# One tile of 128 token rows in eight through products with the whole memory table, and a listed order of work on four engines

## The diff under test

Of every eight tiles one, the dense tile, is worked without gathers. All 16384 down rows are multiplied with the tile's queries (`d_x`, 2 halves of 16 chunks of 4 products), the gelu is taken of all the dots (`d_gelu`, kept in `gs`), a weight for each table row and token is built by products of one-hot matrices, eight tokens at a time (`d_spots`, `d_w`), the two are multiplied (`d_weigh`), and the result is multiplied with all up rows (`d_o`, `d_add`). The down rows are turned once at the start (`table_turns`, 32 chunks, between the pieces of the first stages) and written to DRAM; chunks of both tables are then loaded again in every turn of eight tiles. To make room on the chip many buffers share space, and the expert weights are loaded again for each expert through two buffers; the experts keep one PSUM bank and the dense tile has the other (until the last three steps). Each engine follows a list of pieces written out for a turn of four groups, five turns, with a first and a last part; the dense pieces stand between the others.

```diff
+TURNS = GROUPS // 4
+HALF = EXP // 2
+CH = 4
+NCH = HALF // CH
+ROUND = 8
...
-EO = 4
+EO = 2
...
+        gs = sb("gs", [128, HALF, 128])
+        tb = sb("tb", [128, 4, CH, D])
+        hot1 = sb("hot1", [128, 2, ROUND // 2, EXP])
+        hot2 = sb("hot2", [128, 2, ROUND // 2, 2, HALF])
+        pick = sb("pick", [128, 3, HEADS * TOPK])
+        cols = sb("cols", [128, 2, 64])
+        own = sb("own", [128, 2, 64])
+        qd = sb("qd", [D, 128])
+        wk = gs[:].rearrange("p i n -> p (i n)")[:, 0:(E - 2) * 2 * HID].rearrange("p (e h) -> p e h", e=E - 2)
...
+        wk = gs[:].rearrange("p i n -> p (i n)")[:, 0:(E - 2) * 2 * HID].rearrange("p (e h) -> p e h", e=E - 2)
+        turned = nc.dram_tensor("turned", [2 * NCH * D, CH * EXP], F32, kind="Internal").ap()
...
+            def up_rows(R, half, c):
+                i = half * HALF + c * CH
+                sp.dma_start(tb[:, c % 4, :, :], table.rearrange("(a b) w -> a b w", b=EXP)[:, i:i + CH, D:ROW]).then_inc(d_tab[c % 4], 16)
+            def down_rows(half, c):
+                i = half * NCH + c
+                sp.dma_start(tb[:, c % 4, :, :].rearrange("p a d -> p (a d)"), turned[i * D:i * D + D, :]).then_inc(d_tab[c % 4], 16)
+            def feed(R, half, lo, hi):
+                for c in range(lo, hi):
+                    if R < 0:
+                        continue
+                    sp.wait_ge(d_used, chunk(R, half, NCH + c) + 1)
+                    if c + 4 < NCH:
+                        up_rows(R, half, c + 4)
+                    elif not (half == 1 and R == TURNS - 1):
+                        down_rows(1 - half, c + 4 - NCH)
...
+            gather(0, 0, 2, N, True)
+            gather(1, 1, 0, 128, False)
+            gather(2, 2, 1, 128, False)
+            for R in range(TURNS):
+                gather(R * 7 + 3, R * 8 + 3, 2, 128, False)
+                gather(R * 7 + 4, R * 8 + 4, 0, 128, False)
+                gather(R * 7 + 5, R * 8 + 6, 1, 128, False)
+                gather(R * 7 + 6, R * 8 + 7, 0, 128, False)
+                gather(R * 7 + 7, R * 8 + 8, 1, 128, False)
+                gather(R * 7 + 8, R * 8 + 9, 0, 128, False)
+                gather(R * 7 + 9, R * 8 + 10, 1, 128, False)
...
+            def expert_pe(g, nb, i, both):
                 n = nb * N
+                what, e, half = uses[i]
                 x = z3t[:, 0:nb, :].rearrange("p b n -> p (b n)")
-                for i, (what, e, half) in uses_between(lo, hi):
-                    if not (first(g) and i < 2):
-                        pe.wait_ge(x_out, g * USES + (i - 1))
...
+            def table_turns(lo, hi):
+                for c in range(lo, hi):
+                    pe.wait_ge(rows_in[c % 8], c // 8 * 16 + 16)
+                    if c >= 2:
+                        pe.wait_ge(rows_out, c - 1)
+                    for q in range(CH):
+                        ins = pe.transpose(X[c % 2][:, q * EXP:q * EXP + EXP], gs[:, 4 * (c % 8) + q, :], ident[:])
+                    ins.then_inc(rows_ps, 1)
+            def d_turn(R):
+                pe.wait_ge(d_pick, R + 1)
+                pe.wait_ge(d_act, R * 33 + NCH)
+                for odd in range(2):
+                    r = slice(odd * 64, odd * 64 + 64)
+                    for q in range(3):
+                        ins = mm(X[1][r, q * 64:q * 64 + 64], pick[:, q, :],
+                                 ident[:].rearrange("p (m o) -> p o m", o=2)[:, odd, :], start=True, stop=True)
+                ins.then_inc(d_ps, 1)
+            def d_x(R, half, lo, hi):
+                for c in range(lo, hi):
+                    if R < 0:
+                        continue
+                    if c == 0 and half == 0:
+                        pe.wait_ge(t_qrep, R * 8 + 5)
+                        if first(R):
+                            pe.wait_ge(rows_out, 2 * NCH)
+                        else:
+                            pe.wait_ge(d_dve, R * 34)
+                    elif c == 0:
+                        pe.wait_ge(d_dve, R * 34 + 17)
                     else:
-                        pe.wait_ge(x_out, g * USES + (place["hidden", e, 1] + 1))
-                        for m in range(HB):
-                            ins = mm(X[i % 2][:, 0:n], w2_s[:, e, m, :], ht[:, e % 2, m, 0:n], start=(m == 0), stop=(m == HB - 1))
-                    ins.then_inc(x_ps, 1)
+                        pe.wait_ge(d_act, R * 33 + half * 17 + c)
+                    pe.wait_ge(d_tab[c % 4], loads(R, half, c))
+                    for q in range(CH):
+                        ins = mm(X[1][:, q * 128:q * 128 + 128], tb[:, c % 4, q, :], qd[:], start=True, stop=True)
+                    ins.then_inc(d_used, 1)
+            def d_w(R, half, lo, hi):
+                for r in range(lo, hi):
+                    if R < 0:
+                        continue
+                    pe.wait_ge(d_hot, R * 32 + half * 16 + r + 1)
+                    if r == 0:
+                        pe.wait_ge(d_act, R * 33 + 17 + half * 16)
+                    else:
+                        pe.wait_ge(d_dve, R * 34 + half * 17 + r)
+                    o = X[1][:, :].rearrange("p (i n) -> p n i", n=ROUND)
+                    for p in range(ROUND // 2):
+                        ins = mm(o[:, 2 * p:2 * p + 2, :], hot1[:, r % 2, p, :], hot2[:, r % 2, p, :, :], start=True, stop=True)
+                    ins.then_inc(d_ps, 1)
+            def d_o(R, half, lo, hi):
+                for c in range(lo, hi):
+                    if R < 0:
+                        continue
+                    if c == 0:
+                        pe.wait_ge(d_dve, R * 34 + half * 17 + 16)
+                    pe.wait_ge(d_tab[c % 4], loads(R, half, NCH + c))
+                    for q in range(CH):
+                        i = c * CH + q
+                        ins = mm(X[1][:, 0:D], gs[:, i, :], tb[:, c % 4, q, :], start=(i == 0), stop=(i == HALF - 1))
+                    ins.then_inc(d_used, 1)
...
+                d_x(R, 0, 9, 10)
+                early_scores(d, 2, 3)
+                per_batch(d, l_weighted, 1)
+                early_scores(d, 3, 4)
+                per_batch(d, l_scores, 2)
+                expert(d, 13)
+                sums(d, 6)
+                d_x(R, 0, 10, 11)
+                expert(d, 14)
+                per_batch(d, l_weighted, 2)
+                d_x(R, 0, 11, 12)
+                expert(d, 15)
+                per_batch(d, l_out, 0)
+                per_batch(d, l_out, 1)
+                per_batch(d, l_out, 2)
...
+            def d_turn(R):
+                act.wait_ge(d_ps, R * 33 + 1)
+                copy(own[0:64, 0, :], X[1][0:64, 128:192])
+                copy(own[64:128, 1, :], X[1][64:128, 128:192])
+                copy(cols[:].rearrange("p q m -> p (q m)"), X[1][:, 0:128]).then_inc(d_act, 1)
+            def d_gelu(R, half, lo, hi):
+                for c in range(lo, hi):
+                    if R < 0:
+                        continue
+                    act.wait_ge(d_used, chunk(R, half, c) + 1)
+                    act.activation(gs[:, c * CH:c * CH + CH, :].rearrange("p a n -> p (a n)"), X[1][:, :], ACT.Gelu_apprx_tanh)\
+                        .then_inc(d_act, 1)
+                    i = half * NCH + c + 4
+                    if c + 4 < NCH:
+                        act.dma_start(tb[:, c % 4, :, :].rearrange("p a d -> p (a d)"), turned[i * D:i * D + D, :]).then_inc(d_tab[c % 4], 16)
+                    else:
+                        i = half * HALF + (c + 4 - NCH) * CH
+                        act.dma_start(tb[:, c % 4, :, :], table.rearrange("(a b) w -> a b w", b=EXP)[:, i:i + CH, D:ROW])\
+                            .then_inc(d_tab[c % 4], 16)
...
+                if not (isinstance(g, int) and g >= 4 * TURNS - 1):
+                    f = (e + 2) % E
+                    act.dma_start(w1_b[:, e % 2, :], w1[:, f * HID:f * HID + HID]).then_inc(w_in[e % 2], 16)
+                    act.dma_start(w2_b[:, e % 2, :, :].rearrange("p m d -> p (m d)"), w2[:, f * HID:f * HID + HID]).then_inc(w_in[e % 2], 16)
...
+            def d_spots(R, half, r):
+                if R < 0:
+                    return
+                m = slice(r * ROUND // 2, r * ROUND // 2 + ROUND // 2)
+                shape1, shape2, both = [128, ROUND // 2, EXP], [128, ROUND // 2, HALF], [128, ROUND // 2, 2, HALF]
+                eq = found[:].rearrange("p a b -> p (a b)").rearrange("p (m i) -> p m i", i=HALF)
+                if r == 0:
+                    dve.wait_ge(d_act, R * 33 + 17)
+                if not (r == 0 and half == 0 and first(R)):
+                    dve.wait_ge(d_hot, R * 32 + half * 16 + r)
+                tt(eq, iota[:, half * HALF:half * HALF + HALF].unsqueeze(1).to_broadcast(shape2),
+                   cols[:, 1, m].unsqueeze(2).to_broadcast(shape2), ALU.is_equal).then_inc(d_eq, 1)
+                tt(hot1[:, r % 2, :, :], iota.unsqueeze(1).to_broadcast(shape1),
```

(225 more changed lines are left out.)

3547 lines of the change are left out of this document (3053 added, 494 removed).

## What the kernel has to compute

```python
def _L0_ffn_ref(queries, Wq, bq, keys, w_down_embed, w_up_embed):
    H, E, K = (8, 128, 8)
    q_tok = queries.reshape(-1, D)                       # D = 128
    qh = (q_tok @ Wq.T + bq).reshape(-1, H, 2, HALF)
    sub_scores = jnp.einsum('nhcf,hcef->nhce', qh, keys)
    s, idx = jax.lax.top_k(sub_scores, K)
    all_scores = (s[:, :, 0, :, None] + s[:, :, 1, None, :]).reshape(-1, H, K * K)
    all_idx = (idx[:, :, 0, :, None] * E + idx[:, :, 1, None, :]).reshape(-1, H, K * K)
    best_s, best_pos = jax.lax.top_k(all_scores, K)
    indices = jnp.take_along_axis(all_idx, best_pos, axis=-1)
    w_down = w_down_embed[indices]                       # 16384 rows of 128
    w_up = w_up_embed[indices]
    x = jnp.einsum('nd,nhkd->nhk', q_tok, w_down)
    x = jax.nn.gelu(x)
    vals = x * jax.nn.softmax(best_s, axis=-1)
    out = jnp.einsum('nhk,nhkd->nd', vals, w_up)
    return out.reshape(N, T, D)
...
h = _L0_tok_ref(x, L0_tok_weight, L0_tok_bias)           # (64, 85, 128)
h = h + _L0_attn_ref(_layernorm(h), L0_attn_W_v, L0_attn_W_theta)
h = h + _L0_ffn_ref(_layernorm(h), ...)                  # product-key memory, above
h = h + _L1_attn_ref(_layernorm(h), ...)                 # causal linear attention, 8 heads of 64
h = h + _L1_ffn_ref(_layernorm(h), ...)                  # 8 experts 128 -> 512 -> 128, exact gelu, 2 gates kept
```

## Baseline

| what | value |
|---|---|
| median of 3 runs | 3657.52 us (3656.79 to 3664.5) |
| the profiled execution's own time | 3658.49 us |
| its span in the profile | 3656.8 us |
| PE busy / PEld busy | 2703.2 us (74%) / 1689.9 us (46%) |
| DVE busy | 2132.5 us (58%) |
| ACT busy | 1982.7 us (54%) |
| POOL busy | 2633.2 us (72%) |
| mean granted TensorE clock | 0.804 of full speed |
| moved by DMA | 380.09 MB, 104 GB/s |
| chain that ended last | POOL 60%, issue 20%, PE 12%, ACT 3%, DVE 3% |

### Profiler output for the unedited kernel

How to read it: one execution, slowest core, us unless ns; L and a number is a source line. 1 busy time by engine, 2 the same in 40 slices (tenths; PEclk the granted TensorE clock), 3 DMA queues, 4 the chain that set the end, 5 groups by cost and what they waited for, 6 DMA issues and landing times.

```text
span 3656.8 us, 44785 instructions
## 1 busy us (share of the span) xinstructions
PE 2703.2 (74%) x10631; PEld 1689.9 (46%) x10631; DVE 2132.5 (58%) x13273; ACT 1982.7 (54%) x5053; POOL 2633.2 (72%) x2772
## 2 busy tenths in 40 slices
PE   4455768777777877778687767878777777868688
PEld 2132535454454545445454544545454544545366
DVE  4345655565666556566656556666655666665543
ACT  1334555555556565555656555565655655555554
POOL 3777777777777777777777777777777777777740
PEclk7567878878888887788888788788887878878788
DMA  3234334343434444333434434343333434343420
GB/s 99 81 106 109 107 109 107 110 111 107 110 107 110 107 110 111 106 109 107 110 107 110 111 107 109 107 111 107 110 107 110 111 107 109 107 111 107 108 66 4
DMA packets 155447, 380.09 MB, mean 104 GB/s; under 512 B 50603, under 2 KB 66861, under 8 KB 154925
## 3 DMA queue, kind: packets, MB, share of 16 engines
q0 software_dynamic: 135168, 358.12, 36.1%
q1 hardware_dynamic: 20012, 19.10, 1.6%
HBM read 368.62 MB, written 2.79 MB: 102 GB/s over the span
## 4 chain that ended last, share of the span: by engine, by line
POOL 60%; issue 20%; PE 12%; ACT 3%; DVE 3%; DMA 1%; SPq 0%; POOLq 0%; DVEq 0%; ACTq 0%
POOL ring L456 60%; PE bank_u L533 2%; PE bank_x L679 2%; PE bank_x L675 1%; PE bank_s L524 1%; PE bank_l L609 1%; PE bank_l L617 1%; ACT ring L860 1%; PE bank_l L605 1%; DVE ring L1214 1%; DMA ring<-in_table_dram,idx 1%; ACT ht L921 1%; PE bank_l L571 1%; PE bank_l L584 0%; ACT vx L809 0%
## 5 line engine op out<-in xcount | busy, mean ns | idle before, releaser
L456 POOL DMA_INDIRECT ring<-in_table_dram,idx x2752 | 2630.8, 956 | 892.4 <-issue 888.7
L1214 DVE CUSTOM_DVE_ANT_0 ring<-ring,bank_q 128x128 f32<-128x128 f32 (+1 forms) x2752 | 587.7, 283 | 728.9 <-DMA ring<-in_table_dram,idx 724.3
L860 ACT ACTIVATE ring<-ring,vu 128x128 f32<-128x128 f32 (+1 forms) x2752 | 820.7, 388 | 85.3 <-DVE vu L1220 85.3
L533 PE MATMUL bank_u<-ring,ident 128*128 128x512 f32 (+1 forms) x1376 | 755.7, 700 | 99.7 <-ACT ring L860 99.7
L675 PE MATMUL bank_x<-z3t,w_s 128*128 128x255 f32 (+1 forms) x1408 | 441.7, 449 | 235.3 <-ACT ht L921 235.3
L921 ACT ACTIVATE ht<-bank_x,b_s 128x255 f32<-128x255 f32 (+1 forms) x704 | 288.7, 463 | 446.2 <-PE bank_x L675 444.2
L533 PEld LDWEIGHTS bank_u<-ring,ident 128*128 128x128 f32 (+1 forms) x1376 | 310.1, 231 | 452.1 <-issue 329.3
L675 PEld LDWEIGHTS bank_x<-z3t,w_s 128*128 128x128 f32 x1408 | 295.8, 223 | 341.3 <-ACT ht L921 258.5
L679 PE MATMUL bank_x<-ht,w_s 128*128 128x255 f32 (+1 forms) x1408 | 359.3, 401 | 23.5 <-ACT ht L921 23.5
L679 PEld LDWEIGHTS bank_x<-ht,w_s 128*128 128x128 f32 x1408 | 280.8, 205 | 79.1 <-ACT ht L921 38.4
L524 PE MATMUL bank_s<-ck,qt_s 128*128 128x512 f32 (+1 forms) x344 | 260.1, 849 | 14.6 <-ACT qt_s L809 14.6
(11 more groups left out here) (197 smaller groups left out, 3528.2 us busy)
## 6 DMA issues: line engine op xcount, KB each, us to landing
ring<-in_table_dram,idx POOLq DMA_INDIRECT x2752
w_s<-in_w_dram SPq DMA_DIRECT2D x2, 2048.0 KB
x_s<-in_xg_dram SPq DMA_DIRECT2D x21, 191.2 KB, 4.1
out_dram<-acc SPq DMA_DIRECT2D x21, 127.5 KB, 3.0
h1p<-h SPq DMA_DIRECT2D x43, 42.5 KB
h<-h2p SPq DMA_DIRECT2D x43, 42.5 KB
ring<-in_pq_w_dram SPq DMA_DIRECT2D x1, 512.0 KB, 3.5
ring<-in_pkeys_dram SPq DMA_DIRECT2D x1, 512.0 KB, 4.3
```

Of the source, the lines that this page charges most:

```text
L456: pool.indirect_dma_start(ring[0:rows, u, k, :], None, table, bass.IndirectOffsetOnAxis(ap=idx[0:rows, j, c:c + 1], axis=0)).then_inc(gath ...
L533: ins = mm(U[0:rows, :], ident[0:rows, 0:rows], ring[0:rows, u, 4 * c:4 * c + 4, D:ROW], start=(u == 0 and c == 0), stop=(u == UNITS - 1 a ...
L860: ins = act.activation(up, up, ACT.Copy, scale=vu[0:rows, u, k:k + 1])
L1214: ins = dve.tensor_tensor_reduce(w, w, qrep[r, j, :], 1.0, 0.0, ALU.mult, ALU.add, xu[r, k:k + 1])
```

## Timing with the edit

The kernel now needs 4.4% less time.

The kernel became faster: 3502.98 us median (3489.18 to 3513.15) against 3664.0 us (3656.79 to 3668.68) for the kernel before in the same runs, a ratio of 0.9559 with a 95% interval of 0.9537 to 0.9581. The profiled execution took 3513.96 us, with a span of 3512.2 us (before: 3656.8).

A forecast was written before the change was run, and what follows sets the result against it. The prediction took TensorE, with GpSimd's gathers close behind, to bound each turn. It summed 60 us start, 242 first three tiles, 15 table turning, five turns of 595 (2975) and 190 tail to 3482, predicting 3480 us, range 3330 to 3640.

The forecast's parts named there:

- The gathers set the pace: GpSimd before the change: 2752 gathers run back to back, with no wait worth naming except 161.4 us of issue for 530.
- TensorE's turn exceeds the gathers' 564 us, and its load holds a turn of eight tiles at 595: Turn of eight tiles: TensorE needs 587 us at today's clock against GpSimd's 564; 595 us taken.
- 550 us of TensorE work: TensorE's turn of eight tiles: 587 us of work, lowered to about 550 by a partly lifted clock.
- an allowance of 45: TensorE's turn: added to 550 us to give 595, as it runs in order and waits for ScalarE and VectorE.
- its way to the other side: Four in-order queues interlock and single PSUM banks make products wait: turn 665 us, time 3832 us; chance of slower 0.13.
- Each 128x128 product costs 0.275 us, 106 us a turn: Dense tile on TensorE: 128 products each for dots, weights and output, 0.275 us apiece, 106 us in all.
- A denser load lifts the clock: TensorE in the turns: granted clock rises part of the way from 0.81 to 0.83 towards 0.91.
- A gather costs 1.26 us: GpSimd: about 1.26 us per gather, 80.6 us per tile of 64, about 645 us per eight tiles.
- The tail takes 190 us: Behind the last gather: 190 us instead of 131, with attention of two groups and experts of nearly three.
- The start and the first three tiles: Start of the kernel: 60 us before the first gather, then 242 us for the first three tiles.
- the 15 us for turning the table rows: Start of the kernel: turning the table rows adds 15 us to the sum.

## Review

### Why the prediction was right, and where its reasons failed

The prediction was 3480 us with a range of 3330 to 3640; measured were 3502.98 us, a ratio of 0.9559 to the kernel before.

The main cause of the outcome: five of 43 gathered tiles fewer, 320 gathers at 1.26 us, 403 us of the resource that set the pace. Of the 403 us, 172 come back between the gathers (95 of waits for indices, 41 of waits for a free ring unit, 36 because the gathers themselves became longer) and 83 in a longer tail; the rest, about 146 us between the two profiled executions and 161 between the medians, is the measured gain. That fewer gathers in the old kernel would not do as much is shown by a run of it with 300 gathers left out and nothing else changed: it took 3563.55 us, a ratio of 0.9702, because 274 of 378 us came back as waits. The changed kernel keeps 231 of 403 us up to the last gather, the old one kept 104 of 378. How much of this difference is the new order of work, and how much that the dense tile takes no units of the ring of gathered rows, was not separated.

- "The gathers set the pace" before the change: right for the time that they took, with 3.7 us of waits in the whole trace. But it did not follow that a removed gather is a gained 1.26 us in any order.
- "TensorE's turn exceeds the gathers' 564 us, and its load holds a turn of eight tiles at 595": the length was right, the reason wrong. Turns took about 600 us, and TensorE was 0.89 busy. But with three quarters of the dense products left out the kernel took 3526.33 us, no less than the whole change (ratios 0.9594 and 0.9559). The step that failed is the one from a high busy share to the binding engine. What lengthens a turn is measured: GpSimd waits 95 us in all for the next tile's indices and 41 for ring units, 27 us a turn, and its gathers are longer by 7 us a turn; 564 and these 34 make 598. That 595 came out is luck: the prediction took 550 us of TensorE work and an allowance of 45, read from no row, where the gathers' 564 and 34 us stood. Why the indices are late is argued and not shown. The lists of the four in-order engines are the likely cause, since the amount of the dense tile's work is not: the index waits, 94.8 us, stayed at 85.1 us without those products, at 98.2 without the extra function switches, at 81.5 without either, and at 73.9 with the dense tile small on all three engines. VectorE was busy in 87.8 of 93.6 us of these waits, mostly making the indices waited for, so they began too late. But with the scores for them moved earlier in the lists the kernel took 3518.87 us and the waits moved elsewhere. The prediction had such interlocking as its way to the other side, at 665 us a turn; such waits came, but at 27 us a turn above the gathers' 564 and not 101.
- "Each 128x128 product costs 0.275 us, 106 us a turn": measured 114. "A denser load lifts the clock": right, 0.91 to 0.93 in the turns against 0.81 to 0.83. It also works in reverse: with three quarters of the dense products left out the granted clock between the third tile and the last gather fell from 0.91 to 0.84, and 429 us of products left out took only 179 us off the busy time. The Trainium skill, TensorE: Matmul & The Clock Gate, What's actually happening, says that the throttled state is the default and activity releases it; these two stretches agree in direction.
- "A gather costs 1.26 us": the mean gather rose from 956 to 971 ns, 36 us in all, which the prediction did not have. With all the dense tile's work made small, VectorE's operations cut to a quarter or an eighth among it, it was 956 ns again, and with only the products and the gelu made small 977.
- ScalarE was not in the prediction's sum at all. The dense gelu and the experts' gelu alternate, and the loads of the function table went from 315 to 651, 431 us, nearly all of the growth of ScalarE's busy time (1982.7 to 2419.9). Replacing the dense gelu by a copy took 176 loads away and gave 3479.88 us, a ratio of 0.9461 against 0.9559. That was a real cost, where GpSimd waits for ring units: these waits fell from 44.7 to 11.3 us.
- "The tail takes 190 us": 214.5, right in kind. The start and the first three tiles took 311 us instead of 317: the tiles took 251 us, as before the change, and not 242, and nothing shows of the 15 us for turning the table rows.

The near hit was thus a sum of mostly right sizes whose largest term, the turn, was right by luck under a wrong label. The label matters: it would have sent the next effort to TensorE, where leaving out three quarters of the dense products gained nothing.

### What to carry to other kernels

When a pace-setting engine gets less to do, price first what the other engines' fixed lists do with the freed time: leave the work out in the old kernel and read the waits, and see that what is left out frees the same buffers as the change will. A busy share near 0.9 on TensorE is no proof that it binds; taking work off it tells, with the granted clock and the busy time read beside it, since part of the time comes back. When an engine waits for another, look at what that other one does meanwhile: here it was making the very thing waited for, too late. In these interlocked lists, moving one piece only moved the wait; whether a layout of the whole list would remove it is open.

### What the runs showed of the hardware

- With work taken from TensorE its granted clock fell (0.91 to 0.84 in the turns), and 58% of the time left out came back (429 us of products left out, busy time down by 179). Of the 250 us, 157 are other products that became slower (2395.6 to 2552.4 us, 6.5%); the other 93 are the dense products that stayed, one alone where four had followed each other (332 to 359 ns each against 298 to 302), which is more than the clock's 8%.
- An indirect DMA on GpSimd took longer while VectorE ran a 128x512 tensor-tensor operation with both inputs in SBUF: 88 such gathers averaged 1.257 us against 0.945 for 86 beside one of the same size with an input in PSUM. The mean over all gathers went from 977 to 956 ns when VectorE's dense operations were made small, with the same DMA traffic. Which of the four operations it was is read from the overlaps, not from a run of its own. The Trainium skill, SBUF — State Buffer, Who interferes with whom, says that a VectorE instruction with two SBUF inputs contends with a GpSimd instruction that reads SBUF; the overlaps agree, if the gather's reading of its indices counts as that. The same section infers that building a DMA's descriptors needs only the write side and so is not stalled by such an operation; for these gathers the measurement says otherwise.
- The extra DMA load did not lengthen the gathers: their mean was 956 ns at 109 GB/s (the kernel before, 300 to 3525 us) and 956 ns at 162 GB/s (the changed kernel with the dense tile's work small, 292 to 3200 us). Whether the reloads delayed anything else was not tried.
- A load of ScalarE's function table took 1.283 us, and the next activation began right behind it (in the run with the scores moved, load at 1553.95 us, activation at 1555.24).
